# Weighing the y of expert 0 behind the last hidden block of expert 1

## What was changed

Of expert 1's turn on VectorE, the three weighings of the y of expert 0 are moved from between `h_low(1, 1)` and `hidden(1, 3)` to between `hidden(1, 5)` and `h_low(1, 4)`. `count_extras()` stays where it was. Nothing changes in the turns of the other experts, or on the other engines.

```diff
                 hidden(e, 2)
                 h_low(e, 1)
-                if e < E - 1:
+                if 1 < e < E - 1:
                     weigh_transposed(e - 1)
                 if e == 1:
                     count_extras()
                 hidden(e, 3)
...
                 w_low(e + 1, 2)
                 hidden(e, 5)
+                if e == 1:
+                    weigh_transposed(0)
                 h_low(e, 4)
                 w_low(e + 1, 3)
                 h_low(e, 5)
```

## The program it belongs to

```python
logits = xf @ router_w.T
top_v, top_i = jax.lax.top_k(logits, K)                     # K = 2
probs = jax.nn.softmax(top_v.astype(jnp.float32), axis=-1).astype(logits.dtype)
combine = jnp.sum(jax.nn.one_hot(top_i, E, dtype=x.dtype) * probs[..., None], axis=1)
g = jnp.einsum('th,efh->etf', xf, gate_w)
u = jnp.einsum('th,efh->etf', xf, up_w)
y = jnp.einsum('etf,ehf->eth', jax.nn.silu(g) * u, down_w)
out = jnp.einsum('te,eth->th', combine, y)
```

## Where the time went without the edit

| | |
|---|---|
| Runs | 196.35, 196.85, 198.28 us, median 196.85 |
| Profiled execution | 195.71 us, its span 194.0 us |
| TensorE matmuls busy | 165.8 us (85%) |
| VectorE busy | 146.7 us (76%) |
| ScalarE busy | 114.8 us (59%) |
| GpSimd busy | 88.7 us (46%) |
| Mean granted clock of TensorE | 0.924 |
| Chain that ended last | TensorE 67%, GpSimd 8%, VectorE 8%, DMA 5%, ScalarE 5%, issue 4% |

### Its profile

The page is one execution under the profiler, slowest core; times in us unless marked ns, Lnnn a source line. Parts: engine busy times, 40 slices in busy tenths (PEclk is TensorE's granted clock), DMA queues, the critical chain, the costliest instruction groups (busy, mean ns, idle before and its releaser), DMA issues.

```text
span 194.0 us, 3347 instructions
## 1 busy us (share of the span) xinstructions
PE 165.8 (85%) x1132; PEld 153.2 (79%) x1132; DVE 146.7 (76%) x425; ACT 114.8 (59%) x245; POOL 88.7 (46%) x97
## 2 busy tenths in 40 slices
PE   6930359999889999968999999999999999999930
PEld 5830125499888998966999999999999999999920
DVE  5599999888896869869489679679769859865410
ACT  2075999917963654846477477577577587554100
POOL 8250050016500059856827817826836835436260
PEclk9995557999859999999999999999999999999995
DMA  4899200079433011595496397398398222305040
GB/s 84 292 377 367 68 0 0 0 205 332 140 110 115 2 28 35 145 313 150 92 368 118 37 329 207 40 300 231 34 307 241 25 63 22 34 2 58 0 54 0
DMA packets 18498, 25.81 MB, mean 133 GB/s; under 512 B 6832, under 2 KB 12464, under 8 KB 18480
## 3 DMA queue, kind: packets, MB, share of 16 engines
q1 hardware_dynamic: 14464, 20.38, 31.0%
q0 software_dynamic: 3856, 5.06, 16.2%
q10 hardware_dynamic: 160, 0.15, 0.4%
HBM read 21.35 MB, written 4.49 MB: 133 GB/s over the span
## 4 chain that ended last, share of the span: by engine, by line
PE 67%; POOL 8%; DVE 8%; DMA 5%; ACT 5%; issue 4%; ACTq 0%; POOLq 0%; DVEq 0%
PE ps L605 15%; PE ps L570 10%; PE ps L564 10%; PE ps L565 10%; POOL xg L1401 6%; PE ps L447 4%; DMA xg<-xn_rows,gather_ids 3%; PE ps L515 2%; PE ps L616 2%; PE ps L556 2%; POOL out L1411 2%; PE ps L462 2%; PE ps L465 2%; PE ps L485 2%; PE ps L398 1%
## 5 line engine op out<-in xcount | busy, mean ns | idle before, releaser
L1411 POOL DMA_INDIRECT out<-y,scatter_ids x24 | 40.5, 1688 | 40.7 <-DVE y L1238 32.6
L564 PE MATMUL ps<-xt_hi,w_hi 128*128 128x288 f32 (+1 forms) x176 | 50.4, 301 | 1.7 <-DVE att L1070 1.7
L565 PE MATMUL ps<-xt_hi,w_lo 128*128 128x288 f32 (+1 forms) x176 | 49.4, 295 | 0.0
L1401 POOL DMA_INDIRECT xg<-xn_rows,gather_ids x24 | 30.6, 1274 | 23.2 <-DVE gather_ids L1212 16.2
L570 PE MATMUL ps<-xt_lo,w_hi 128*128 128x288 f32 (+1 forms) x176 | 38.0, 297 | 0.4 <-DVE xt_lo L1054 0.4
L310 DVE TENSOR_TENSOR w_lo<-raw,w_hi 128x688 fp32r<-128x688 f32 (+2 forms) x42 | 34.8, 849 | 0.2
L564 PEld LDWEIGHTS ps<-xt_hi,w_hi 128*128 128x128 f32 (+1 forms) x176 | 32.7, 186 | 1.9 <-DVE att L1070 1.9
L565 PEld LDWEIGHTS ps<-xt_hi,w_lo 128*128 128x128 f32 (+1 forms) x176 | 32.9, 187 | 0.0
L810 ACT CAST w_hi<-raw 128x688 fp32r<-128x688 f32 (+1 forms) x42 | 32.5, 791 | 0.2
L570 PEld LDWEIGHTS ps<-xt_lo,w_hi 128*128 128x128 f32 (+1 forms) x176 | 28.0, 186 | 0.6 <-DVE xt_lo L1054 0.6
L796 ACT ACTIVATE att<-ps 128x288 f32<-128x288 f32 (+1 forms) x40 | 16.4, 410 | 16.4 <-PE ps L570 15.9
(11 more groups left out here) (188 smaller groups left out, 292.9 us busy)
## 6 DMA issues: line engine op xcount, KB each, us to landing
raw<-in_down SPq DMA_DIRECT2D x8, 640.0 KB, 6.6
raw<-in_gate SPq DMA_DIRECT2D x8, 624.0 KB, 4.4
raw<-in_up SPq DMA_DIRECT2D x8, 624.0 KB, 6.1
xn_rows<-xn SPq DMA_DIRECT2D x2, 528.0 KB, 3.0
xs<-in_x SPq DMA_DIRECT2D x1, 1024.0 KB, 6.9
raw<-in_down_rest SPq DMA_DIRECT2D x16, 48.0 KB, 5.9
raw<-in_gate SPq DMA_DIRECT2D x8, 64.0 KB, 4.4
raw<-in_up SPq DMA_DIRECT2D x8, 64.0 KB, 6.3
```

What stands on the lines that cost most here:

```text
L564: nc.tensor.matmul(out, w_hi[s][:, c:c + width], xt_hi[:, k, :], start=(k == 0), stop=False)
L565: nc.tensor.matmul(out, w_lo[s][:, c:c + width], xt_hi[:, k, :], start=False, stop=False)
L1401: pool.indirect_dma_start(out=xg[e % XG_SLOTS][t][:], out_offset=None, in_=scratch, in_offset=bass.IndirectOffsetOnAxis(ap=gather_ids[0:ro ...
L1411: pool.indirect_dma_start(out=out_rows, in_=y[e % 2][t][:], in_offset=None, out_offset=bass.IndirectOffsetOnAxis(ap=scatter_ids[0:rows, c: ...
```

## Measured

New time over old: 1.0141, so slower.

| | before | after |
|---|---|---|
| Executions, us | 196.35 to 198.28, median 196.97 (4) | 197.81, 199.68, 200.43, 201.20, median 200.06 |
| Ratio of the times | | 1.0141, 95% interval 1.0075 to 1.0206 |
| Profiled execution, its span | 195.71 us, 194.0 us | 201.20 us, 199.4 us |
| TensorE matmuls busy | 165.8 us | 170.4 us |
| Mean granted clock of TensorE | 0.924 | 0.911 |

The kernel became slower by 1.4%, about 2.8 us. Ratios and their intervals leave out the executions that took over 1.5% longer than the quickest of their kernel, medians take in all. TensorE runs the same 1,132 matmuls and is busy 4.5 us longer with them: 2.1 us longer up to the transposes of expert 0's y, where the program is the same, and 2.4 us longer from there on. So behind the change matmuls were not only held up: some of them took longer.

A forecast was written before the change was run, and what follows sets the result against it. TensorE was taken to bound the stretch, held up by two arrivals of gathered rows in turn. Of 1.66 us removed, about 1.6 return as a longer wait, a sum of 0, so 196.6 us, between 195.3 and 197.8.

The forecast's parts named there:

- The stop is removed: Ahead of block 5 on TensorE: the 1.66 us of idle time goes away, so block 5 starts at 85.44 us.
- The gain is taken back by the gather of expert 2: Ahead of the transposes of expert 2's rows: about 1.6 of the 1.66 us turn into a longer wait.
- The sum of 0 for waits alone: Over the stretch: 1.66 us removed and about 1.6 us of longer wait sum to 0, give or take 0.3 us.
- The clock stays at 1.00: Around TensorE's idle piece of about 2.1 us: no clock fall forecast; a fall to half gives 199.5 us, slower side 7%.

The follow-up runs named there:

- the change's second profile: The changed kernel timed once more with no edit, beside the kernel before on the same chip: ten executions, median 199.60 us, ratio 1.009.

## Looking back

### Why the prediction was wrong

The prediction said 196.6 us, between 195.3 and 197.8, with 88% for no change of over 1%. The kernel took 200.06 us, 1.4% more than before (interval 0.75% to 2.06%).

**The main cause.** Moving the y of expert 0 on VectorE let TensorE run its last hidden block of expert 1 without the stop ahead of it, and so pushed all of its idle time to one place, the wait for expert 2's gathered rows: 2.3 to 2.9 us there in place of 0.43. At the end of that idle time or just behind it the granted clock fell from 1.00 to 0.50, that is from 2.4 to 1.2 GHz, for about 7 us, and the transposes and the down product of expert 1 ran at it: 6.6 to 6.8 us in place of 4.5 from the down product's first matmul to its last. Shown by giving TensorE something to do in that gap: with 16 unused matmuls there the clock stayed at 1.00 and the median fell from 199.60 to 197.06 us, with 8 to 196.49, beside 197.54 for the kernel before on the same chip. In the same 7 us of the traces TensorE ran 53 matmuls with the 16 in the gap, and 33 without.

**The stop is removed: right.** The prediction had block 5 start without the 1.66 us wait. In the trace after the change it starts with no idle time.

**The gain is taken back by the gather of expert 2: right.** It reckoned that the y would be done 2.1 us behind block 5's end and that the rows, not the y, would end the wait. The y was done 1.76 us behind it, and the gather ended the last wait ahead of the transposes in every profile. In one profile of the change the time from the transposes of expert 0's y to expert 2's first rows was 7.92 us, where it was 7.93 before; in the other it was 8.52, so that 0.59 us of that one is a later arrival. Weighing the y at an earlier place, over 3 us before its banks were needed, left the time where the change had it (199.44 us).

**The sum of 0 for waits alone: right, as far as the runs tell.** With the clock kept up by 8 matmuls, the rest of the kernel from the y's transposes on took 105.61 us, and before 105.65. With 16 it took 106.30, as expert 2's rows came some 0.6 us later. The gathers were issued at the same distance from the y's transposes in the profiles before and after, but the rows came between 7.68 and 8.55 us behind those transposes over all eight profiles, for reasons that the runs don't show.

**The clock stays at 1.00: this step failed.** The prediction saw the danger, that the idle time in one piece of about 2.1 us would let the clock fall to half for some microseconds, priced it at 199.5 us, and then gave it a share of a chance of 7%. It happened in both profiles of the change, and by the mean clock, 0.909 to 0.911, in all 14 executions. The price, 2.9 us over the forecast, was well sized: in the change's second profile, whose rows came at the same time as before, the stretch from the first transposes to the down product cost 0.45 us more and the stretch from the down product to the last scatter 2.31, together 2.76 us. What was wrong was to put this cost at nothing in the sum and to give it so small a chance, for neither of which a reason was given. The full clock of the stretch before was no sign of safety, as that stretch held its idle time apart, with 1.84 us of matmuls between, and the change took that spacing away. And the trace before had a fall within an idle time to go by:

```profile
22.65 2.05 PE L447 MATMUL ps<-raw,ident 128*128 128x512 f32 x2 [11.04 <-ACT minus_ident L709]
...
13.50:14.00 0.50, 0.00 (x0) 0.00 (x0) 0.50 (x3) 0.50 (x3) 0.50 (x1) 1.00 1.07 309
...
14.20:14.40 0.20, 0.00 (x0) 0.00 (x0) 0.17 (x2) 0.20 (x1) 0.00 (x0) 0.50 1.13 356
```

The first line is of the timeline, the others are windows (the clock stands third from the end). TensorE stopped at 22.65 - 11.04 = 11.61 us, and the clock was 0.50 from 14.2 us, some 2.5 us later. The new gap was reckoned at 2.1 us and came out at 2.3 and 2.9.

The page "TensorE: Matmul & The Clock Gate" of the Trainium skill, section "What's actually happening", puts it the way round that would have helped: "the default state is throttled, and activity releases the throttle." The traces agree with its two levels: the granted clock was 1.00 ahead of the gap and 0.50 behind it, and went between the two within a microsecond.

The same page, in "HAM oscillation — how this bites in real kernels", tells of matmuls that start at half clock after a wait for a DMA, which is what this case shows with 1.04 us for four transposes that took 0.68. The waits told of there are 3 to 5 us; here the clock fell with a wait of 2.31 us, and the measurement decides.

**What is left open.** That the clock fell for the idle time in that gap is shown; how long the idle time must be, and how close its pieces must lie, is not. With two matmuls put in the middle of the gap (pieces of 1.43, 0.48 and 0.47 us) it fell in 8 of 10 executions, judged by the mean clock, and 2 kept it; whether those two had a shorter gap isn't known. The kernel before is not wholly safe either: in 6 of 38 executions its mean clock was 0.911 to 0.916 where the others had 0.923 and more, and where it fell in those isn't known, as there is no trace of one of them. Nor was it looked into why profiles of programs that are alike up to this stretch reach it up to 2.6 us apart.

### What to carry to other kernels

When a change removes a stall ahead of a wait that it can't move, the idle time doesn't vanish, it gathers at that wait; a sum of waits then gives 0, as here, and is blind to the clock. Add up TensorE's idle time at the place where it will lie after the change, and if the trace has a fall of the clock in or behind an idle time anywhere, price the work behind the new gap at half clock with a real chance. Look at the mean granted clock of each timed execution as well: 0.910 against 0.925 sorted these kernels more sharply than their times did, and a few unused matmuls in the gap are a cheap test of this cause.

### What the runs showed of the hardware

- The longest stop alone doesn't tell, nor does the sum over the stretch. In one profile 1.66 us, then 1.84 us of matmuls, then 0.43 and 0.43 us left the clock at 1.00; in another 1.43, 0.48 and 0.47 us, with only two matmuls and two transposes between them, had it at 0.50 behind them, although neither the longest piece nor the sum was larger.
- The fall can come as late as TensorE's next work. In the five profiles that have it, it came between 0.16 us before and 0.36 us after the start of expert 2's first transposes (estimates from the clock in tenths of a microsecond). In the kernel before, near 14 us, it came some 2.5 us after TensorE had stopped, and in the changed kernel's first profile some 4.0 us after the same stop.
- It lasts well past the gap: about 6.8 us at half clock in each of the five, for 2.4 to 3.2 us of idle time, with TensorE busy in every microsecond from 95 us to the end of it.
- The same program can fall on either side: with two matmuls in the middle of the gap, two of ten executions took 196.6 to 196.8 us and eight took 199.1 to 200.6.
